# The moments of x3: statistics on VectorE, or a sum with the add and squares on ScalarE

## The chip, the cores and the metric

The kernel runs on one core of a Trainium2 chip. The metric is the time of one execution on the device, in microseconds (us). Before the change three runs took 5371.78, 5370.52 and 5360.73 us; the median is 5370.52.

## The reference

The input x is a batch of 16 images, each 16 channels of 256 x 256 pixels in fp32. Four layers follow each other, and each adds to its input a function of the group-normalised input (8 groups of 2 channels):

```
x = x + L0(gn(x))      # a circular 3x3 convolution over the 16 channels
x = x + L1(gn(x))      # small 3x3 convolutions, mish, an inverted product, a 3x3 convolution of 64 channels, a channel gate
x = x + L2(gn(x))      # a 16x16 mix of channels, leaky (0.1), then (y - min) / (max - min) per channel
x = x + L3(gn(x))      # gates by the sign of dot products with the other half's column sums
```

`gn` needs, for each channel pair, the mean and the variance of its input. What is called x3 here is the input of the fourth layer, the result of the third: x3 = x2 + (leaky(z) - min) / (max - min). Its moments (mean, and mean of squares) are what the change concerns.

## The kernel before

**Layout.** An image lies in SBUF in `xt` as 32 blocks of 8 rows: 128 partitions are 8 rows by 16 channels, a block is 256 columns wide. Two images fit. Work on an image goes by pairs of blocks, 16 pairs (`PAIRS`) of 128 x 512 elements. The kernel writes each engine's instructions by hand in order, with semaphores between the engines.

**The two phases.** `phases` (line 246) runs, for each image i, `features(i - 1, i, i + 1)` and then `middle(i, i + 1)`. In `features` TensorE computes the many small convolutions of layer 1 of image i, in 11 steps d (0 to 10, and one more to drain). Each step has three parts. Around them stand the third and fourth layer of the image before (t = i - 1), whose data are called "tail" in the code: the y pass of layer 3 in the steps 0 to 2, its group statistics in step 3, the gates in steps 4 and 5, and the output from step 6. `middle` holds layer 0 of the next image, the end of layer 1 and the first pass of layer 2. After the last image `late` does the tail alone, with no convolution beside it.

**The y pass.** For each pair k: TensorE multiplies x2 with the scaled weights into a PSUM bank (line 627, `layer2`); from pair 10 on only one bank is free for it, so that pair k + 1 waits for the eviction of pair k. ScalarE evicts it, scaled, into slot k % 4 of `yt` (line 739, `y_evicted`). VectorE applies leaky in place (line 929) and adds the result and a constant onto the pair in `xt` (line 935), which then holds x3. Between those two instructions, in the time in which the result of leaky settles, VectorE takes the statistics of the pair before it (line 932, BATCH_NORM_STATS). GpSimd sums the pairs of x3 into `acc` (line 369, `add_up`). Which pairs stand in which part of a step is in `Y_STEPS`: none, 0-1 and 2-3 in step 0; 4-5, 6-7 and 8-9 in step 1; 10-11, 12-13 and 14-15 in step 2.

**After it.** In step 3 VectorE takes the statistics of pair 15, aggregates all (line 822) and forms the mean and the mean of squares (line 940). TensorE averages them over groups (line 411, `group_stats`), behind a few matmuls of layer 1's last convolution (line 499).

**What stands around it on each queue.** ScalarE evicts, in each step, two halves of the bottom convolution into `fb` (line 691), the y pairs of part 0, two halves of the top convolution into `ft` (line 680), the y pairs of part 1, the reduced result into `qt` (line 699), and the y pairs of part 2. TensorE's last quarter of a part of convolutions (lines 425 and 452) needs the first of the two evictions. The eviction into `fb` also waits for the landing of the stores of `near_b` (line 362) made from that buffer two steps before. GpSimd's queue holds, in each step, the 16 loads of `rt` (line 350) for the step after, the stores of `near_b` for the step before, and then its sums (`ADD_STEPS`: pairs 0-2, 3-7, 8-12 and 13-15 in steps 0 to 3). So the loads of a step stand behind the sums of the step before it. VectorE's other work in a step is one product (line 843, `qt`) and one sum (line 848, `ti`).

Of the kernel before, what the change touches and what calls it, by code (L numbers as in the profile page):

```python
# [80 lines left out]
def build(nc, x, consts, n_scr, out):  # L81
# [7 lines left out]
    with ctx:  # L89
# [3 lines left out]
        def sem(name):  # L93
            return ctx.enter_context(nc.semaphore(name))
# [26 lines left out]
        expo = sb("expo", [P, 2])  # L121
        bnx, bn1, bn3 = (sb(n, [P, PAIRS, 6]) for n in ("bnx", "bn1", "bn3"))
        mvh, gsh, tvh = sb("mvh", [P, 2]), sb("gsh", [P, 4]), sb("tvh", [P, 4])
# [35 lines left out]
        chain = [sem("chain_head"), sem("chain_tail")]  # L159
        x_stats, x1_stats, x3_stats = sem("x_stats"), sem("x1_stats"), sem("x3_stats")  # L160
        stat_ready, group_ready, var_ready, rstd_ready = (
# [507 lines left out]
        def _(act):  # L669
# [64 lines left out]
            def y_evicted(t, k):  # L734
                if k == 0:
                    act.wait_ge(coef2_ready, t + 1)
                act.wait_ge(y_summed, t * PAIRS + k + 1)
                need(act, y_added, t * PAIRS + k + 1 - Y_SLOTS)
                nc.scalar.activation(yt[:, k % Y_SLOTS, :], psum[:, y_bank(k), :],  # L739
                                     ACT.Identity, scale=inv[:, :], bias=binv[:, :]).then_inc(y_used, 1)  # L740

            def out_half(t):
# [5 lines left out]
            def second(t, i, d, part):  # L748
                if t is not None:
                    for k in y_pairs(d, part):  # L750
                        y_evicted(t, k)
                    if d == 6 and part == 0:
                        out_half(t)
                outputs(i, PASSES[d, part])
# [37 lines left out]
            def late(t):  # L792
                for k in range(PAIRS):
                    y_evicted(t, k)
                out_half(t)

# [4 lines left out]
        def _(dve):  # L801
# [121 lines left out]
            def y_added_up(t, k):  # L923
                if k == 0:
                    dve.wait_ge(coef2_ready, t + 1)
                if k < PAIRS:
                    dve.wait_ge(y_used, t * PAIRS + k + 1)
                    y = yt[:, k % Y_SLOTS, :]
                    V.scalar_tensor_tensor(out=y, in0=y, scalar=0.1, in1=y, op0=ALU.mult, op1=ALU.max).then_inc(leaky_made, 1)  # L929
                if k > 0:  # L930
                    dve.wait_ge(y_added, t * PAIRS + k)
                    V.bn_stats(bn3[:, k - 1, :], blocks(t, 2 * (k - 1), 2)).then_inc(x3_stats, 1)
                if k < PAIRS:
                    dve.wait_ge(leaky_made, t * PAIRS + k + 1)
                    V.scalar_tensor_tensor(out=blocks(t, 2 * k, 2), in0=y.rearrange("p (b w) -> p b w", w=SIDE), scalar=cst[:, :],  # L935
                                           in1=blocks(t, 2 * k, 2), op0=ALU.add, op1=ALU.add).then_inc(y_added, 1)

            def y_moments(t):
                aggregate(TAIL, t, x3_stats, bn3, mvt[:, :])
                V.scalar_tensor_tensor(out=mvt[:, 1:2], in0=mvt[:, 0:1], scalar=mvt[:, 0:1], in1=mvt[:, 1:2],  # L940
                                       op0=ALU.mult, op1=ALU.add).then_inc(stat_ready[3], 1)

# [36 lines left out]
            def features(t, i, n):  # L979
                for d in range(STEPS + 1):  # L980
# [4 lines left out]
                    if t is not None:  # L985
                        for k in y_pairs(d, 0):
                            y_added_up(t, k)
                        if d == 3:
                            y_added_up(t, PAIRS)
                            y_moments(t)  # L990
                            y_groups(t)
# [55 lines left out]
            def late(t):  # L1047
                for k in range(PAIRS + 1):
                    y_added_up(t, k)
# [126 lines left out]
```

## Time and profile before

| | |
|---|---|
| median of three runs | 5370.52 us |
| the profiled execution | 5353.91 us, span 5352.1 us |
| mean granted clock of TensorE | 0.922 |
| TensorE busy | 4527.1 us (85%) |
| VectorE busy | 2492.8 us (47%) |
| ScalarE busy | 2081.6 us (39%) |
| GpSimd busy | 2539.4 us (47%) |

The span runs from the first to the last instruction that the profiler saw. Busy time says how long an engine had an instruction under way. The chain of waits says who held up whom: it goes back from the last instruction, at each step to what released it. The granted clock is a share of 2.4 GHz; a stretch at 0.50 is one at 1.2 GHz. Times in timelines are in us from the start of the span; in square brackets stands how long the engine was idle before the instruction and what ended that. In `PE L499`, PE is TensorE's matmul, L499 the line of the kernel. PEld is its weight load, ACT ScalarE, DVE VectorE, POOL GpSimd.

### The profile page before, as it was taken

How to read it: one execution, taken by the hardware profiler on the slowest of the kernel's cores; microseconds unless marked ns; L12 is line 12 of the kernel's file. 1: busy time of each engine (PE TensorE's matmuls, PEld its weight loads, DVE VectorE, ACT ScalarE, POOL GpSimd, SP SyncE). 2: the span in 40 equal slices, each digit the busy share in tenths (PEclk: the TensorE clock that was granted, in tenths of full speed). 3: DMA queues.
4: the chain of work that ended last, by engine and by line, in shares of the span. 5: the costliest groups of instructions: out<-in, count | busy, mean ns of one | idle time of the engine just before them, and what ended most of it. 6: DMA issues, size and time to landing. Idle time of an engine off the chain costs nothing.

```text
span 5352.1 us, 174570 instructions
## 1 busy us (share of the span) xinstructions
PE 4527.1 (85%) x78352; PEld 1748.1 (33%) x78352; DVE 2492.8 (47%) x4434; ACT 2081.6 (39%) x2465; POOL 2539.4 (47%) x4107
## 2 busy tenths in 40 slices
PE   4888979889798897989889798897988979888894
PEld 1332323333233332333323233332333323333231
DVE  1236353462634636454463544626345264453626
ACT  2334344342443434444333443424434344443432
POOL 3617356182552726437173461725527264371731
PEclk7999989999898998989989899998988989899896
DMA  4837648375583756848377483755837568474761
GB/s 120 182 97 185 191 120 200 110 174 163 139 209 98 170 151 160 219 99 195 110 178 189 119 211 107 169 161 138 212 94 163 159 159 212 97 181 118 181 170 32
DMA packets 592614, 821.64 MB, mean 154 GB/s; under 512 B 146752, under 2 KB 477312, under 8 KB 591872
## 3 DMA queue, kind: packets, MB, share of 16 engines
q0 software_dynamic: 222720, 471.08, 37.9%
q1 hardware_dynamic: 369152, 339.40, 22.8%
q8 instruction: 620, 10.16, 0.8%
q14 instruction: 122, 1.00, 0.1%
HBM read 400.40 MB, written 134.78 MB: 100 GB/s over the span
## 4 chain that ended last, share of the span: by engine, by line
PE 64%; DMA 7%; POOL 6%; SPq 6%; DVE 6%; issue 6%; ACT 5%; ACTq 0%; POOLq 0%; DVEq 0%
PE psum L499 23%; PE psum L452 16%; PE psum L616 8%; PE psum L425 8%; POOL rt L350 4%; PE psum L627 4%; SPq L312 3%; DMA near_b<-fb 3%; PE psum L437 3%; DMA normalised<-near_t 2%; POOL near_b L362 2%; ACT xt L720 1%; ACT near_t L789 1%; SPq L272 1%; DMA rt<-normalised 1%
## 5 line engine op out<-in xcount | busy, mean ns | idle before, releaser
L350 POOL DMA_DIRECT2D rt<-normalised x2688 | 1530.8, 574 | 499.9 <-DMA normalised<-near_t 267.8
L452 PE MATMUL psum<-ft,wab 32*32 32x512 f32 x33792 | 1612.4, 600 | 157.1 <-issue 102.5
L499 PE MATMUL psum<-near_t,w 128*32 128x512 f32 x5760 | 1461.9, 612 | 32.3 <-ACT psum L704 15.9
L499 PE MATMUL psum<-near_b,w 128*32 128x512 f32 x5664 | 1462.1, 613 | 6.7 <-issue 6.6
L425 PE MATMUL psum<-rt,w 30*32 30x512 f32 x11264 | 1025.8, 636 | 213.0 <-DMA rt<-normalised 160.8
L362 POOL DMA_DIRECT2D near_b<-fb x1056 | 579.8, 573 | 985.7 <-PE psum L499 941.6
L452 PEld LDWEIGHTS psum<-ft,wab 32*32 32x32 f32 x33792 | 711.8, 105 | 657.6 <-issue 526.3
L843 DVE TENSOR_TENSOR qt<-psum,qt 128x2048 f32<-128x2048 f32 (+1 forms) x176 | 385.9, 2192 | 872.7 <-PE psum L452 840.1
L848 DVE TENSOR_TENSOR ti<-psum,qt 128x2048 f32<-128x2048 f32 (+1 forms) x176 | 386.3, 2195 | 826.4 <-PE psum L452 698.1
L680 ACT ACTIVATE ft<-psum,bcol 128x1024 f32<-128x1024 f32 (+1 forms) x352 | 378.8, 1076 | 857.0 <-PE psum L425 857.0
L627 PE MATMUL psum<-xt,wls 128*128 128x512 f32 x1024 | 621.9, 717 | 95.3 <-ACT yt L739 61.9
L691 ACT ACTIVATE fb<-psum,bcol 128x1024 f32<-128x1024 f32 (+1 forms) x352 | 378.6, 1076 | 756.2 <-PE psum L425 638.7
L499 PEld LDWEIGHTS psum<-near_t,w 128*32 128x32 f32 x5760 | 320.0, 111 | 963.2 <-issue 872.2
L616 PE MATMUL psum<-xt,w0s 32*32 32x512 f32 x12192 | 463.9, 638 | 74.4 <-ACT xt L720 73.0
L699 ACT ACTIVATE qt<-psum,bcol 128x2048 f32<-128x2048 f32 (+1 forms) x176 | 332.7, 1890 | 313.8 <-PE psum L437 304.1
L425 PEld LDWEIGHTS psum<-rt,w 30*32 30x32 f32 x11264 | 241.8, 107 | 544.1 <-issue 257.8
L369 POOL TENSOR_TENSOR acc<-acc,xt 128x512 f32<-128x512 f32 x256 | 360.9, 1410 | 110.1 <-DVE xt L935 97.8
L704 ACT ACTIVATE psum<-psum,bcol 128x512 f32<-128x512 f32 x256 | 169.0, 660 | 584.7 <-PE psum L499 483.2
L627 PEld LDWEIGHTS psum<-xt,wls 128*128 128x128 f32 x1024 | 187.3, 215 | 518.3 <-issue 353.2
L929 DVE SCALAR_TENSOR_TENSOR yt<-yt 128x512 f32<-128x512 f32 x256 | 247.8, 968 | 200.1 <-ACT yt L739 198.2
L499 PEld LDWEIGHTS psum<-near_b,w 128*32 128x32 f32 x5664 | 307.1, 111 | 23.4 <-issue 21.3
L1019 DVE BATCH_NORM_STATS2 bn<-xt 128x6 f32<-128x512 f32 x256 | 158.1, 680 | 316.8 <-ACT xt L720 316.8
(122 smaller groups left out, 3736.0 us busy)
## 6 DMA issues: line engine op xcount, KB each, us to landing
rt<-normalised POOLq DMA_DIRECT2D x2688, 120.7 KB, 4.9
near_b<-fb POOLq DMA_DIRECT2D x1056, 128.0 KB
near_t<-ti SPq DMA_DIRECT2D x1040, 128.0 KB
xt<-x_dram SPq DMA_DIRECT2D x512, 128.0 KB
normalised<-near_t SPq DMA_DIRECT2D x496, 129.0 KB, 2.9
out_dram<-xt SPq DMA_DIRECT2D x496, 128.0 KB
out_dram<-xt SPq DMA_DIRECT2D x16, 112.0 KB
normalised<-near_t SPq DMA_DIRECT2D x16, 96.8 KB, 2.4
```

The source lines that it names most:

```text
L350: pool.dma_start(rt[32 * g:32 * g + 30, 2 * (t % 2) + s % 2, half, 0:GROUPS * PAD - 2], bass.AP(src.tensor, src.offset, [[ROW_N, 10], [1, ...
L362: pool.dma_start(near_b[:, at, 1:SIDE + 1], fb[t % 2][slot::4, :, s % 2, :]).then_inc(nb_loaded[t % 2], 16)
L369: nc.gpsimd.tensor_tensor(acc[:, :].rearrange("p (b w) -> p b w", w=SIDE), acc[:, :].rearrange("p (b w) -> p b w", w=SIDE), blocks(t, 2 * ...
L425: done = nc.tensor.matmul(psum[32 * g:32 * g + 32, a, 0:SIDE * n], w1[row:row + 30, kind, :], rt[row:row + 30, 2 * (t % 2):2 * (t % 2) + n ...
L452: done = nc.tensor.matmul(psum[32 * c:32 * c + 32, 4 + g, 0:SIDE * n], wab[32 * g:32 * g + 32, int(n == 1), part, dx, :], ft[t % 2][32 * g ...
L499: last = nc.tensor.matmul(bank[rows:rows + 32, :], w2[:, kind, tap, :], ring[:, at:at + 2, dx:dx + SIDE], start=(k == 0), stop=(k == TAPS ...
L616: last = nc.tensor.matmul(dst, weight, xt[row:row + 32, at:at + 2, dx:dx + SIDE], start=begin, stop=end)
L627: nc.tensor.matmul(psum[:, y_bank(k) if again else 2 + k % 2, :], wls[:, :], blocks(t, 2 * k, 2), start=True, stop=True).then_inc((z_summe ...
L680: nc.scalar.activation(ft[t % 2][:, 2 * turn:2 * turn + 2, 0:n, 1:SIDE + 1], psum[:, 0:2, 0:SIDE * n].rearrange("p a (s w) -> p a s w", w= ...
L691: nc.scalar.activation(fb[t % 2][:, 2 * turn:2 * turn + 2, 0:n, :], psum[:, 0:2, 0:SIDE * n].rearrange("p a (s w) -> p a s w", w=SIDE), AC ...
L843: V.tensor_tensor(product, src, product, ALU.mult).then_inc(ab_mult, 1)
L848: V.tensor_tensor(ti[:, :, 0:n, :], src, product, ALU.add).then_inc(ti_made, 1)
```

## The change

VectorE's statistics of x3 go, and with them the tile `bn3`. The add of line 935 also gives its sum over the pair, into a column of the new tile `ysum`. ScalarE gets a new instruction for each pair, `y_square`: the Square of the pair of x3, whose elements go into the slot of `yt` that the pair has left, and whose sum goes into a column of `ysq`. An eviction into a slot now also waits for the Square that used the slot before (`y_squared`). On ScalarE's queue the Squares of one part's pairs stand behind the evictions of the next part's; those of pairs 14 and 15 stand in part 0 of step 3. In `late` the Square of pair k - 2 stands behind the eviction of pair k. `y_moments` sums the 16 columns of each and divides by the number of elements, in three small instructions on VectorE. The add no longer has an instruction between it and leaky.

```diff
-        bnx, bn1, bn3 = (sb(n, [P, PAIRS, 6]) for n in ("bnx", "bn1", "bn3"))
+        bnx, bn1 = (sb(n, [P, PAIRS, 6]) for n in ("bnx", "bn1"))
+        ysum, ysq = sb("ysum", [P, PAIRS]), sb("ysq", [P, PAIRS])
...
@@ ScalarE
                 need(act, y_added, t * PAIRS + k + 1 - Y_SLOTS)
+                need(act, y_squared, t * PAIRS + k + 1 - Y_SLOTS)
                 nc.scalar.activation(yt[:, k % Y_SLOTS, :], psum[:, y_bank(k), :],
                                      ACT.Identity, scale=inv[:, :], bias=binv[:, :]).then_inc(y_used, 1)
+
+            def y_square(t, k):
+                act.wait_ge(y_added, t * PAIRS + k + 1)
+                nc.scalar.activation(yt[:, k % Y_SLOTS, :].rearrange("p (b w) -> p b w", w=SIDE), blocks(t, 2 * k, 2), ACT.Square,
+                                     accum_out=ysq[:, k:k + 1]).then_inc(y_squared, 1)
...
                     for k in y_pairs(d, part):
                         y_evicted(t, k)
+                    for k in y_pairs(*((d, part - 1) if part else (d - 1, PARTS - 1))):
+                        y_square(t, k)
...
             def late(t):
                 for k in range(PAIRS):
                     y_evicted(t, k)
+                    if k >= 2:
+                        y_square(t, k - 2)
+                y_square(t, PAIRS - 2)
+                y_square(t, PAIRS - 1)
                 out_half(t)
...
@@ VectorE
-                if k < PAIRS:
-                    dve.wait_ge(y_used, t * PAIRS + k + 1)
-                    y = yt[:, k % Y_SLOTS, :]
-                    V.scalar_tensor_tensor(out=y, in0=y, scalar=0.1, in1=y, op0=ALU.mult, op1=ALU.max).then_inc(leaky_made, 1)
-                if k > 0:
-                    dve.wait_ge(y_added, t * PAIRS + k)
-                    V.bn_stats(bn3[:, k - 1, :], blocks(t, 2 * (k - 1), 2)).then_inc(x3_stats, 1)
-                if k < PAIRS:
-                    dve.wait_ge(leaky_made, t * PAIRS + k + 1)
-                    V.scalar_tensor_tensor(out=blocks(t, 2 * k, 2), in0=y.rearrange("p (b w) -> p b w", w=SIDE), scalar=cst[:, :],
-                                           in1=blocks(t, 2 * k, 2), op0=ALU.add, op1=ALU.add).then_inc(y_added, 1)
+                dve.wait_ge(y_used, t * PAIRS + k + 1)
+                y = yt[:, k % Y_SLOTS, :]
+                V.scalar_tensor_tensor(out=y, in0=y, scalar=0.1, in1=y, op0=ALU.mult, op1=ALU.max).then_inc(leaky_made, 1)
+                dve.wait_ge(leaky_made, t * PAIRS + k + 1)
+                V.scalar_tensor_tensor(out=blocks(t, 2 * k, 2), in0=y.rearrange("p (b w) -> p b w", w=SIDE), scalar=cst[:, :],
+                                       in1=blocks(t, 2 * k, 2), op0=ALU.add, op1=ALU.add, accum_out=ysum[:, k:k + 1]).then_inc(y_added, 1)
...
             def y_moments(t):
-                aggregate(TAIL, t, x3_stats, bn3, mvt[:, :])
-                V.scalar_tensor_tensor(out=mvt[:, 1:2], in0=mvt[:, 0:1], scalar=mvt[:, 0:1], in1=mvt[:, 1:2],
-                                       op0=ALU.mult, op1=ALU.add).then_inc(stat_ready[3], 1)
+                dve.wait_ge(y_added, (t + 1) * PAIRS)
+                V.reduce_sum(mvt[:, 0:1], ysum[:, :], AX.X)
+                dve.wait_ge(y_squared, (t + 1) * PAIRS)
+                link(TAIL, V.reduce_sum(mvt[:, 1:2], ysq[:, :], AX.X))
+                V.tensor_scalar(mvt[:, :], mvt[:, :], 1.0 / (PIXELS // BLOCK), None, ALU.mult).then_inc(stat_ready[3], 1)
```

## Rows read from the trace of the kernel before

**Rows 1.** The page: shares of the chain that ended last, by engine.

```profile
PE 64%; DMA 7%; POOL 6%; SPq 6%; DVE 6%; issue 6%; ACT 5%; ACTq 0%; POOLq 0%; DVEq 0%
```

**Rows 2.** Timeline, last image: start us, length us, engine, line, [idle before].

```profile
5270.97 0.68 DVE L929 SCALAR_TENSOR_TENSOR yt<-yt 128x512 f32<-128x512 f32 x1
5271.19 1.50 POOL L369 TENSOR_TENSOR acc<-acc,xt 128x512 f32<-128x512 f32 x1 [0.69 <-DVE xt L935]
...
5271.57 0.68 DVE L932 BATCH_NORM_STATS2 bn<-xt 128x6 f32<-128x512 f32 x1
5272.18 1.06 DVE L935 SCALAR_TENSOR_TENSOR xt<-yt,cst,xt 128x512 f32<-128x512 f32 x1
...
5273.16 0.68 DVE L929 SCALAR_TENSOR_TENSOR yt<-yt 128x512 f32<-128x512 f32 x1
```

**Rows 3.** Chain of waits, seventh image: start us, us, what held it.

```profile
2381.14 0.60 DVE bn L932
2381.74 0.66 DVE xt L935
...
2382.53 1.50 POOL acc L369
...
2396.88 5.77 DMA near_b<-fb
...
2431.84 0.61 DVE bn L932
```

**Rows 4.** Timeline of TensorE, same image: its three pauses.

```profile
2404.01 0.99 PE L452 MATMUL psum<-ft,wab 32*32 32x512 f32 x1 [3.46 <-ACT fb L691]
...
2421.30 1.13 PE L627 MATMUL psum<-xt,wls 128*128 128x512 f32 x2 [1.82 <-ACT yt L739]
...
2433.47 0.58 PE L411 MATMUL psum<-mvt,avg 128*128 128x2 f32 x4 [2.08 <-DVE mvt L940]
```

**Rows 5.** Timeline of ScalarE, same image, step 2.

```profile
2411.15 1.11 ACT L680 ACTIVATE ft<-psum,bcol 128x1024 f32<-128x1024 f32 x1 [0.43 <-PE psum L425]
...
2418.61 1.97 ACT L699 ACTIVATE qt<-psum,bcol 128x2048 f32<-128x2048 f32 x1 [0.44 <-PE psum L437]
```

**Rows 6.** Stretches: A:B, us, busy of PE, PEld, DVE, ACT, POOL, PEclk, DMA.

```profile
458.94:480.97 22.03, 17.12 (x275) 5.89 (x289) 20.43 (x23) 10.79 (x11) 21.63 (x29) 1.00 0.67 163
778.76:806.38 27.62, 22.80 (x275) 6.93 (x289) 21.21 (x23) 10.90 (x11) 27.22 (x40) 0.75 0.63 163
...
sum 371.60, PE 299.74 PEld 95.59 DVE 307.69 ACT 163.27 POOL 365.10; mean PE 19.98 PEld 6.37 DVE 20.51 ACT 10.88 POOL 24.34
...
2426.00:2434.00 8.00, 5.92 (x136) 2.77 (x120) 5.17 (x7) 2.23 (x2) 7.40 (x14) 1.00 0.77 184
...
2433.47:2439.47 6.00, 6.00 (x132) 3.19 (x132) 0.66 (x5) 1.11 (x1) 4.05 (x8) 0.72 0.96 208
```

**Rows 7.** Groups by shape: xcount | busy us, mean ns | idle before, releasers.

```profile
L962 DVE SCALAR_TENSOR_TENSOR yt<-xt,gm,vs 128x256 f32<-128x256 f32 x512 | 212.8, 480 | 1.2
...
L782 ACT ACTIVATE xt<-xt,ad 128x512 f32<-128x512 f32 x256 | 185.0, 805 | 2.4 <-DVE ad L881 2.4
...
L704 ACT ACTIVATE psum<-psum,bcol 128x512 f32<-128x512 f32 x256 | 169.0, 660 | 584.7 <-PE psum L499 483.2 <-PE psum L496 90.9 <-PE psum L503 10.6
...
L704 ACT ACTIVATION_READ_ACCUMULATOR psum<-psum,bcol 128x1 f32 x256 | 49.4, 193 | 0.0
...
L962 DVE DVE_READ_ACCUMULATOR yt<-xt,gm,vs 128x1 f32 x512 | 41.7, 81 | 0.0
...
L822 DVE BATCH_NORM_AGGREGATE mvt<-bn 128x2 f32<-128x96 f32 x16 | 9.4, 588 | 0.6
...
L672 ACT ACT_TABLE_LOAD x1 | 1.3, 1283 | 13.2 <-POOL near_b L332 13.2
```

**Rows 8.** Timeline of VectorE and of GpSimd, same image, beside little else.

```profile
2381.66 0.73 DVE L935 SCALAR_TENSOR_TENSOR xt<-yt,cst,xt 128x512 f32<-128x512 f32 x1
...
2379.39 1.20 POOL L369 TENSOR_TENSOR acc<-acc,xt 128x512 f32<-128x512 f32 x1 [0.69 <-DVE xt L935]
```

More of the change, by code:

```diff
@@ L159, in build @@
         chain = [sem("chain_head"), sem("chain_tail")]
-        x_stats, x1_stats, x3_stats = sem("x_stats"), sem("x1_stats"), sem("x3_stats")
+        x_stats, x1_stats, y_squared = sem("x_stats"), sem("x1_stats"), sem("y_squared")
         stat_ready, group_ready, var_ready, rstd_ready = (
@@ L988, in features @@
                         if d == 3:
-                            y_added_up(t, PAIRS)
                             y_moments(t)
@@ L1047, in late @@
             def late(t):
-                for k in range(PAIRS + 1):
+                for k in range(PAIRS):
                     y_added_up(t, k)
```

## The prediction

> **What bounds the kernel now.** I read the page's chain of waits first. TensorE holds 64% of it, and DMA, GpSimd, SyncE's queue, VectorE and ScalarE share the rest at 5 to 7% each [rows 1]. So VectorE's total of busy time decides nothing. A change on VectorE and ScalarE counts only where the chain passes through them, or where it makes TensorE pause. Four places touch the moments of x3. I looked at them in the timeline and in the chain of the seventh image (the one that starts at 2364 us), and then counted how often each recurs.
>
> First, the last image has no convolution beside it. There the x3 loop itself is the chain, with a period of 5273.16 - 5270.97 = 2.19 us per pair of blocks [rows 2].
>
> Second, in the other fifteen images the chain of the first steps runs from leaky through the statistics of the pair before (0.60), the add (0.66) and GpSimd's sum (1.50). Then come GpSimd's loads of rt and stores of near_b, whose landing lets ScalarE evict fb [rows 3]. TensorE, ahead by then, idles 3.46 us for that eviction [rows 4].
>
> Third, in step 2 ScalarE has almost no room. It idles 0.43 us before ft L680 and 0.44 us before qt L699 [rows 5], and TensorE waits 1.82 us for the y eviction behind that qt [rows 4].
>
> Fourth, the group matmul L411 waits 2.08 us for the moments [rows 4].
>
> A fifth thing is the clock. From the eviction of fb in step 2 to that in step 3, an image takes 22.03 us at granted clock 1.00 and 27.62 at 0.75. The fifteen stretches sum to 371.60, which is 371.60 - 15 x 22.03 = 41 us above fifteen undisturbed ones [rows 6]. The clock is at its lower level (1.2 of 2.4 GHz) for part of 13 of them. In the seventh image it fell after the pause of 3.46 us. After L411's pause of 2.08 us it is at 0.72 over 6 us; after the pause of 1.82 us it stayed at 1.00 [rows 4, 6]. L411's fall stands in 14 of the 15 images (fifteen stretches of 6 us like the last of rows 6, one of them at 1.00).
>
> **The change, part by part.** Removed are 256 BATCH_NORM_STATS of 0.68 us [rows 2], 16 aggregates of 0.59 and a small multiply-add [rows 7]. VectorE is free of 256 x 0.68 = 174 us, nearly all beside other work. Added are 256 accumulator reads on VectorE (0.081 each [rows 7]), 256 Squares with a read-out on ScalarE, and 48 small reductions and scalings.
>
> *Price of a Square.* No row shows one. The nearest is Mish with accumulated output on as many elements, 0.660 + 0.193 for the read. Back-to-back activations overlap by about 0.08 (the group L782 has mean 0.805 but 185.0/256 = 0.723 each) [rows 7]. Two such overlaps leave 0.69; I take 0.70 per Square and 1.40 per pair of Squares. Ends: 0.58 with the read hidden (0.66 - 0.08), 1.00 with the slower L782 and nothing overlapping (0.805 + 0.193). An added instruction cannot be below nothing.
>
> *Price of the accumulated add.* L962 takes 0.480 on half as many elements, and its read starts before its end, about 0.07 more per instruction than without one; ends 0 and 0.16 (two reads' worth).
>
> *Step A, steps 0 and 1.* The statistics between leaky and add go (-0.60). The add must then wait for the leaky result, some 0.12 later than back-to-back, and its own result is some 0.03 to 0.07 later: I take -0.45 for GpSimd's sum, its loads, the landing and fb. Two Squares stand before fb of step 1 and two behind each later pair of evictions. They hold TensorE up by 1.0 us early on, but this comes out of its 3.46 us of slack, which drops to 3.46 - 0.45 - 1.0 = 2.0. If a Square costs 1.00, the slack is about 1 us and still covers. -0.45 x 15 = -6.8.
>
> *Step B, step 2.* Squares 8 and 9 stand before ft L680: 1.40 less 0.43 idle is 0.97, of which TensorE feels 0.55, since it reaches the matmuls that need ft 0.4 later. Seven of the fifteen stretches have a mean clock under 0.9; there TensorE takes longer and ScalarE idles longer, and I count nothing. So +0.55 x 8 images = +4.4. Squares 10 and 11 stand before qt L699: 1.40 - 0.44 = +0.95, and the y eviction behind it, which TensorE already waits for, is late by all of it. +0.95 x 15 = +14.3. The pause of 1.82 becomes 2.7. With a Square at 1.00 the two cost +0.6 more each, at 0.58 some 0.25 less.
>
> *Step C, step 3.* After VectorE's qt L843 came the last statistics (0.61 [rows 3]), the aggregate 0.59 and the multiply-add with its gaps, 1.6 us in all. Now Squares 14 and 15 run on ScalarE beside L843 and end about 0.3 after it. Two sums and a scaling of some 0.17 to 0.2 follow in part behind. 0.8 instead of 1.6: -0.8 x 15 = -12. L411's pause becomes 2.08 - 0.95 + 0.15 = 1.3. If the Squares are slow, half of this gain goes.
>
> *Step D, the last image.* The obvious sum is 16 x 0.60 = -9.6. I don't take it, for a reason that the rows show. The add is 1.06 here and 0.73 in a place where GpSimd has nothing to add; the sum on GpSimd is 1.50 here and 1.20 nearly alone [rows 2, 8]; leaky (0.60 to the next start) plus add (0.98) plus the part of statistics under which GpSimd's sum runs fill the 2.19 exactly [rows 2]. The statistics lay in the shadow of GpSimd's sum, which VectorE's two-input instructions must take turns with. Take the statistics away and the add waits for that sum. I take 0 for the loop, +1.1 for the accumulator reads (16 x 0.07), -0.3 for the tail, together +1. Ends: -9 and +4 (the evictions now also wait behind Squares).
>
> The Trainium skill, SBUF — State Buffer, Who interferes with whom, says that a VectorE instruction with two SBUF inputs and a GpSimd instruction that reads SBUF exclude each other for a whole instruction. By that rule the loop stays at 2.19 and the image gains nothing; the stretched add of 1.06 agrees. Without it the gain would be 9.6.
>
> *Step E, the clock.* The pause before fb shrinks from 3.46 to about 2.0: low stretches after it, worth 41 us in all, become fewer; I take a quarter, -10 (ends 0 and -41). The pause before the y eviction grows from 1.82 to 2.7 and should now bring the clock down as the one of 2.08 does. One such fall costs about 1.5 us (0.72 instead of 1.00 over 6 us is 1.7 of full-speed work): +20 (ends 0 and +35). L411's pause shrinks to 1.3 and its fall, 1.5 x 14 = 21, goes in two images of three: -14 (ends 0 and -21).
>
> **The sum.** -6.8 + 18.7 - 12 = 0 from steps A to C, +1 from D, -4 from E: -3 us. The profiled execution took 5353.9 (span 5352.1); it would take 5351. The median of the runs shown is 5370.5, 16.6 above it, so I forecast 5367 for the median.
>
> **Rivals.** *1, faster.* The clock decides, and both shrunken pauses fall below what brings it down: -41 and -21, against +10 to +20 for the grown one: about -45, 5325. For it: the stretches depend on the clock alone (22.03 at 1.00, 27.62 at 0.75). Against: L411's pause of 2.08 us brings it down, and 2.0 is close to that.
>
> *2, slower.* ScalarE's queue becomes the bound in step 2. Place: the two Squares before qt L699. From 0.44 us per pair of Squares on, each further 0.1 costs 1.5 us over fifteen images. At 0.90 per Square steps A to C come to +14 (qt +6, ft +3, moments +4, rounded), the pause there brings the clock down in every image (+22), while the fall after fb stays: +14 + 22 + 1 - 5 = +32, 5402. For it: both gaps in front are only 0.43 and 0.44 us. Against: the moments get shorter in the same image.
>
> *3, the loop of the last image loses its 9.6.* Alone it moves my sum to -14. Against it is the stretched add.
>
> *4, Square is not in the loaded function table.* One load took 1.283 us [rows 7], and some 16 would be needed per image: +300. The page of before shows one load for Mish, Identity, Relu and Copy together, so cheap functions come with it. The Trainium skill, ScalarE: Activation LUTs, Table sets: the hidden batching unit, says cheap functions stand in every set; by it nothing is loaded. No row shows Square.
>
> **How the numbers follow.** No measurement of this kernel tells less than 0.2% (10.7 us) from nothing. My forecast, -3 with its own range of -11 to +11, has 0.34; rival 1 with all between -11 and -45 has 0.33; rival 2 with +11 to +50 has 0.29; rival 3 0.03, rival 4 0.01. Hence faster 0.36, same 0.34, slower 0.30. The range runs from 5330 to 5402, which leaves out about a tenth on either side.
>
> **What would show it.** Step A: fb of step 2 starts 0.4 to 0.5 us earlier after the first leaky, and TensorE's pause before it is near 2.0. Step B: no idle time before L680 and L699 in step 2; a y eviction wait near 2.7. Step C: L411 waits 1.3. Step D: a period of 2.2 to 2.3 per pair, add near 1.1 plus a read. Step E: the granted clock of the same fifteen stretches, and of the 6 us behind L411. I am wrong if the loop's period falls to 1.6, if a Square takes over 0.9, or if the fifteen stretches' clock changes alike in all.

## The result and the profile after

The changed kernel took 5307.41 us (median of four runs, 5298.32 to 5341.85) and the kernel before, run beside it, 5371.15 (5360.73 to 5378.75): ratio 0.9894, 95% interval [0.9845, 0.9944]. A second set of six runs gave 0.992 [0.9899, 0.994], or 43 us of 5374. The prediction said 5367 within 5330 to 5402. It was wrong: the kernel became some 0.8 to 1% faster, and its 5307.41 lies below the range. Every ratio here is taken against the old kernel run in the same set.

The profiled execution of the changed kernel took 5315.67 us, span 5313.9, granted clock 0.924. The two profiles differ by 38 us. That of before was quick for its kernel (5353.9, 17 under the median) and that of after 8 slow for its own.

On the page of after, the chain that ended last, which answers to [rows 1]. TensorE holds 63% instead of 64, VectorE 4% instead of 6, GpSimd 9 instead of 6:

```profile
PE 63%; POOL 9%; SPq 7%; DMA 6%; issue 6%; ACT 5%; DVE 4%; ACTq 0%; POOLq 0%; DVEq 0%
```

The timeline of after (start us, us, engine, line, [idle before]): first the seventh image, which answers to [rows 4, 5], then the last one, which answers to [rows 2]:

```profile
2395.00 1.03 PE L453 MATMUL psum<-ft,wab 32*32 32x512 f32 x1 [3.09 <-ACT fb L692]
...
2403.47 0.62 ACT L746 ACTIVATE yt<-xt 128x512 f32<-128x512 f32 x1
2403.99 0.19 ACT L746 ACTIVATION_READ_ACCUMULATOR yt<-xt 128x1 f32 x1
2404.25 1.11 ACT L681 ACTIVATE ft<-psum,bcol 128x1024 f32<-128x1024 f32 x1
...
2411.48 0.62 ACT L746 ACTIVATE yt<-xt 128x512 f32<-128x512 f32 x1
...
2412.09 0.62 ACT L746 ACTIVATE yt<-xt 128x512 f32<-128x512 f32 x1
2412.61 0.19 ACT L746 ACTIVATION_READ_ACCUMULATOR yt<-xt 128x1 f32 x1
2412.71 1.95 ACT L700 ACTIVATE qt<-psum,bcol 128x2048 f32<-128x2048 f32 x1
...
2415.38 2.07 PE L628 MATMUL psum<-xt,wls 128*128 128x512 f32 x2 [2.49 <-ACT yt L741]
...
2425.02 2.29 DVE L856 TENSOR_TENSOR qt<-psum,qt 128x2048 f32<-128x2048 f32 x1 [5.24 <-PE psum L453]
2427.23 0.16 DVE L948 TENSOR_REDUCE mvt<-ysum 128x1 f32<-128x16 f32 x1
2427.43 0.17 DVE L950 TENSOR_REDUCE mvt<-ysq 128x1 f32<-128x16 f32 x1
2427.64 0.17 DVE L951 TENSOR_SCALAR mvt<-mvt 128x2 f32<-128x2 f32 x1
...
2427.95 0.58 PE L412 MATMUL psum<-mvt,avg 128*128 128x2 f32 x4 [1.09 <-DVE mvt L951]
...
5236.21 0.68 DVE L941 SCALAR_TENSOR_TENSOR yt<-yt 128x512 f32<-128x512 f32 x1
5236.43 1.50 POOL L370 TENSOR_TENSOR acc<-acc,xt 128x512 f32<-128x512 f32 x1 [0.70 <-DVE xt L943]
5236.93 1.55 DVE L943 SCALAR_TENSOR_TENSOR xt<-yt,cst,xt 128x512 f32<-128x512 f32 x1
5238.41 0.08 DVE L943 DVE_READ_ACCUMULATOR xt<-yt,cst,xt 128x1 f32 x1
5238.41 0.68 DVE L941 SCALAR_TENSOR_TENSOR yt<-yt 128x512 f32<-128x512 f32 x1
```

The reader is to see five things. Before ft L681 and before qt L700 ScalarE has no idle time left (0.43 and 0.44 before). Two Squares with their reads take 1.23 us (2411.48 to 2412.71), or 0.61 each. The wait for the y eviction grew from 1.82 to 2.49, and that for the group matmul shrank from 2.08 to 1.09. The moments are ready 0.50 us behind the qt product (2427.31 to 2427.81), and the matmul follows at 2427.95. In the last image the statistics are gone, the add has grown from 1.06 to 1.55, and the period is 5238.41 - 5236.21 = 2.20 us, as before.

In the groups by shape of after the new instructions have these prices (columns as in [rows 7]):

```profile
L943 DVE SCALAR_TENSOR_TENSOR xt<-yt,cst,xt 128x512 f32<-128x512 f32 x256 | 285.9, 1117 | 9.1
...
L746 ACT ACTIVATE yt<-xt 128x512 f32<-128x512 f32 x256 | 158.0, 622 | 5.3 <-DVE xt L943 5.2
L746 ACT ACTIVATION_READ_ACCUMULATOR yt<-xt 128x1 f32 x256 | 49.5, 193 | 0.0
...
L943 DVE DVE_READ_ACCUMULATOR xt<-yt,cst,xt 128x1 f32 x256 | 20.6, 80 | 0.0
```

And the stretches of after, with the columns of [rows 6]: a mixed one, the one at full clock, the sum of the fifteen, and the 6 us behind L412 in the seventh image:

```profile
451.98:481.43 29.45, 23.96 (x275) 7.11 (x289) 17.88 (x22) 14.46 (x24) 28.55 (x41) 0.71 0.64 159
...
3040.13:3062.85 22.72, 17.12 (x275) 5.46 (x289) 18.82 (x22) 14.22 (x24) 22.25 (x30) 1.00 0.65 159
...
sum 404.97, PE 323.07 PEld 97.64 DVE 276.30 ACT 215.97 POOL 396.76; mean PE 21.54 PEld 6.51 DVE 18.42 ACT 14.40 POOL 26.45
...
2427.95:2433.95 6.00, 5.97 (x140) 2.88 (x140) 1.61 (x6) 2.08 (x2) 0.38 (x1) 1.00 0.30 90
```

From fb to fb the fifteen stretches are not shorter but 33 us longer (404.97 against 371.60). The gain stands elsewhere: the clock behind the group matmul is 1.00 in all fifteen images, where it was 0.72 or lower in fourteen.

To place it I cut each of the fifteen images at the same events and took the means (us per image; "low" is the time at 1.2 GHz). The events are the start of the first y eviction, the starts of the evictions into fb of steps 2 and 3, the start of the group matmul, and the instruction on VectorE that makes the y pass's constant from the next image's minimum and maximum. Between that one and the next first y lie some 10 to 11 us that stand in no column. The last column is the last image from that instruction to the end:

```
                first y   fb step 2   fb step 3  group matmul   low,      low,      last
                to fb 2   to fb 3     to group   to next image  fb2-fb3   6 behind  image
before            28.22     24.78       7.09       251.97        6.78      3.53      90.4
before, again     28.22     25.51       7.09       252.54        8.87      3.70      90.6
after             27.57     27.00       6.11       249.11       10.47      0.00      91.3
after, again      27.78     25.65       6.12       251.59        7.69      0.00      91.6
no_squares        27.99     25.96       5.99       251.51        9.54      0.00      90.5
squares_added     28.27     26.60       7.09       251.48        9.78      3.41      92.5
fill_l411         28.25     24.87       7.63       251.85        6.80      0.00      89.1
moments_late      27.41     26.79       7.02       251.27        9.10      2.50      92.1
late_filled       27.36     25.05       6.93       250.56        5.69      0.00      92.2
squares_spread    27.32     24.82       6.11       249.88        6.14      0.00      91.3
spread_again      27.41     26.05       6.12       250.47        9.56      0.00      91.4
fill_fb_y         27.66     26.13       6.11       250.64        1.77      0.00      91.5
spread_fill       27.45     22.75       6.01       249.94        0.62      0.00      91.6
```

Columns one and three repeat to 0.2 and 0.01 us between profiles of one kernel. Column two does not: the same code gave 24.78 and 25.51, and 27.00 and 25.65. The single profile of after was unlucky there. Column four moves as well: 251.97 and 252.54 before, but 249.11 and 251.59 after, which is 37 us over fifteen images for the same code. Up to the next eviction into fb it repeats (14.88 and 15.00 before, 13.29 and 13.30 after); what varies comes later in the image.

### The profile page after: what moved, and what is told of

Its sections match the earlier page's. It is cut to its first block, busy times and chain, and to the rows that moved or that the text cites. A ratio compares the mean times of both kernels' runs of the same rounds, so it can differ in the third digit from the quotient of the medians.

```text
span 5313.9 us, 175113 instructions
## 1 busy us (share of the span) xinstructions
PE 4521.8 (85%) x78352; PEld 1732.5 (33%) x78352; DVE 2393.7 (45%) x4450; ACT 2230.4 (42%) x2977; POOL 2543.8 (48%) x4107
## 4 chain that ended last, share of the span: by engine, by line
PE 63%; POOL 9%; SPq 7%; DMA 6%; issue 6%; ACT 5%; DVE 4%; ACTq 0%; POOLq 0%; DVEq 0%
PE psum L500 23%; PE psum L453 15%; PE psum L617 8%; PE psum L426 7%; POOL rt L351 5%; PE psum L628 4%; SPq L313 3%; PE psum L438 3%; DMA near_b<-fb 2%; POOL near_b L363 2%; SPq L292 2%; DMA normalised<-near_t 2%; POOL acc L370 2%; SPq L273 2%; ACT xt L721 1%
## 5 line engine op out<-in xcount | busy, mean ns | idle before, releaser
L453 PE MATMUL psum<-ft,wab 32*32 32x512 f32 x33792 | 1588.4, 588 | 150.8 <-issue 103.2
L426 PE MATMUL psum<-rt,w 30*32 30x512 f32 x11264 | 1012.8, 632 | 204.3 <-DMA rt<-normalised 157.8
L453 PEld LDWEIGHTS psum<-ft,wab 32*32 32x32 f32 x33792 | 697.9, 103 | 648.3 <-issue 515.1
L628 PE MATMUL psum<-xt,wls 128*128 128x512 f32 x1024 | 635.2, 730 | 106.1 <-ACT yt L741 73.6
L681 ACT ACTIVATE ft<-psum,bcol 128x1024 f32<-128x1024 f32 (+1 forms) x352 | 378.6, 1076 | 757.3 <-PE psum L426 754.2
L700 ACT ACTIVATE qt<-psum,bcol 128x2048 f32<-128x2048 f32 (+1 forms) x176 | 332.3, 1888 | 289.7 <-PE psum L438 289.6
L721 ACT ACTIVATE xt<-psum,nb 128x1024 f32<-128x1024 f32 x128 | 135.9, 1113 | 416.4 <-PE psum L617 313.2
```

The costliest lines, as they stand in the source:

```text
L426: done = nc.tensor.matmul(psum[32 * g:32 * g + 32, a, 0:SIDE * n], w1[row:row + 30, kind, :], rt[row:row + 30, 2 * (t % 2):2 * (t % 2) + n ...
L453: done = nc.tensor.matmul(psum[32 * c:32 * c + 32, 4 + g, 0:SIDE * n], wab[32 * g:32 * g + 32, int(n == 1), part, dx, :], ft[t % 2][32 * g ...
L628: nc.tensor.matmul(psum[:, y_bank(k) if again else 2 + k % 2, :], wls[:, :], blocks(t, 2 * k, 2), start=True, stop=True).then_inc((z_summe ...
L681: nc.scalar.activation(ft[t % 2][:, 2 * turn:2 * turn + 2, 0:n, 1:SIDE + 1], psum[:, 0:2, 0:SIDE * n].rearrange("p a (s w) -> p a s w", w= ...
```

## The experiments

**The changed and the old kernel again.** No edit.

> The changed kernel once more, for a second profile. Theory P (the pauses): what repeats in every execution is the pause of L411 (near 1.1 us instead of 2.08), no fall of the clock behind it (fifteen stretches of 13.3 us from L411 to the next fb instead of 14.9) and fb of step 2 some 0.6 us earlier; together about -3.2 us per image, -48 in all. The stretch between the fb of step 2 and that of step 3 is a matter of luck: its low clock varies from execution to execution by 20 us or more. Rival Q (nothing but noise beyond the instructions): the ratio lies near 0.995 (-25 us), and the profile of before happened to be a quick one. P expects a ratio of 0.988 to 0.992.

> The kernel before once more, for a second profile. Theory P: the stretches that follow from the instructions alone come again as in the first: 7.1 us from fb of step 3 to L411, 14.9 from L411 to the next fb. The stretch between the fb of steps 2 and 3 differs from image to image and between the two profiles by 1 us or more on average (24.8 in the first), and so does what lies behind step 4. Rival Q (the profiles differ only where the code does): all mean stretches within 0.2 us of the first profile.

Measured: the changed kernel 5334.63 (5313.51 to 5344.59, six runs) against 5374.47 (eleven), the ratio of 0.992 above, at the upper edge of theory P's 0.988 to 0.992; the old one 5368.99 in one execution, clock 0.92, with 25.51 from fb to fb where the first profile had 24.78. Windows of the changed kernel, again: its sum from fb to fb, and a group matmul:

```profile
sum 384.71, PE 303.20 PEld 94.84 DVE 268.08 ACT 215.86 POOL 376.97; mean PE 20.21 PEld 6.32 DVE 17.87 ACT 14.39 POOL 25.13
...
2438.67:2444.67 6.00, 5.96 (x140) 2.87 (x140) 1.61 (x6) 2.08 (x2) 0.94 (x2) 1.00 0.40 105
```

The sum of before, again:

```profile
sum 382.58, PE 311.18 PEld 97.68 DVE 311.14 ACT 163.41 POOL 375.53; mean PE 20.75 PEld 6.51 DVE 20.74 ACT 10.89 POOL 25.04
```

So the sum moves by 20 us in the changed kernel and by 11 in the old one without a change of code. In two pairs of profiles the change costs 33.4 and 2.1 us there, 17.7 on average.

**Is it the clock behind L411?** The old kernel, with six unused matmuls where TensorE would wait for the moments:

```diff
+            def fill(bank, n):
+                for _ in range(n):
+                    nc.tensor.matmul(psum[:, bank, 0:SIDE], avg[:, 0, :], avg[:, 0:2, :], start=True, stop=True)
...
             def groups_y(t):
+                fill(3, 6)
```

> The kernel before, with six matmuls more in front of TensorE's wait for the moments of x3 (their result is not used), about 1.7 us of work inside the pause of 2.08 us. Nothing else is shorter: the moments come as late as before. Theory P: the clock does not fall behind L411, the stretch to the next fb goes from 14.9 to 13.3 us in all images, -24 us in all, ratio 0.9955. Rival R (the gain comes from the moments being ready earlier, the clock only goes along): no change or slower by the matmuls, ratio 1.000 to 1.002.

Measured: 5340.59, ratio 0.9942 [0.9923, 0.9962]. The windows of this kernel: the sum from fb to fb is that of before (373.05 against 371.60), and behind the group matmul, in 15 of 15 images, the clock is 1.00:

```profile
sum 373.05, PE 300.31 PEld 95.62 DVE 310.11 ACT 163.24 POOL 366.73; mean PE 20.02 PEld 6.37 DVE 20.67 ACT 10.88 POOL 24.45
...
2446.08:2452.08 6.00, 5.89 (x141) 2.80 (x139) 1.69 (x6) 2.16 (x3) 3.86 (x7) 1.00 0.88 206
```

The fill makes the group matmul itself 0.54 us later (7.63 against 7.09), and the kernel is still 31 us faster (20 to 41 by the interval). From the group matmul to the next eviction into fb it takes 13.20 us instead of 14.88; -1.68 + 0.54 is -1.14 per image or -17 us, so the rest of the 31 is not placed. The old kernel was losing much of what the change brings to one fall of the clock in 14 of its 15 images.

**The moments made late again.** The changed kernel with two reductions of no use in front of the last:

```diff
+                V.reduce_sum(dots[:, 0:1], yt[:, 0, :], AX.X)
+                V.reduce_sum(dots[:, 1:2], yt[:, 1, 0:SIDE], AX.X)
                 link(TAIL, V.reduce_sum(mvt[:, 1:2], ysq[:, :], AX.X))
```

> The changed kernel with two reductions more on VectorE (512 and 256 elements, into places that are written again later) between the two sums of the moments: the moments come about 1 us later, as before the change, and the pause of L411 goes from 1.1 back to about 2.1 us. Theory P (the clock falls after the longer pause, and half of the gain is that fall): +1.0 us for the wait and +1.6 for the fall, +2.6 per image, +39 us in all against the changed kernel. Rival R (the wait alone counts): +15 us.

And the same with four unused matmuls in that pause:

> The kernel with the late moments, and four matmuls whose result is not used in front of TensorE's wait for them (about 1.7 us of work in a pause of 2.1). Theory P: no fall of the clock behind L411, so +15 us against the changed kernel, 24 us less than with the late moments alone. Rival R: the same as with the late moments alone.

Measured: 0.9972 [0.9949, 0.9996] (5341.21, twelve runs) and 0.9927 [0.9902, 0.9952] (5313.69, six runs). In the timeline of the late kernel the pause is back at 2.01:

```profile
2436.31 0.58 PE L412 MATMUL psum<-mvt,avg 128*128 128x2 f32 x4 [2.01 <-DVE mvt L953]
```

Its windows behind the group matmul show the low level in 11 of 15 images; here one of each kind, the seventh image and the third:

```profile
1137.42:1143.42 6.00, 5.97 (x140) 2.87 (x140) 1.61 (x6) 2.08 (x2) 1.70 (x4) 1.00 0.63 144
...
2436.31:2442.31 6.00, 6.00 (x132) 3.18 (x132) 0.65 (x5) 1.12 (x1) 0.89 (x2) 0.72 0.42 112
```

With the fill the moments come just as late (6.93 against 7.02 us behind fb) but no image shows the low level:

```profile
2417.59:2423.59 6.00, 6.00 (x141) 2.91 (x140) 1.57 (x6) 2.04 (x2) 4.31 (x8) 1.00 0.91 219
```

By the ratios the delay costs 28 us (0.9972 against 0.992, from two sets; 39 were expected), and filling gives 24 back (0.9972 against 0.9927, one set), as theory P said. By the table the wait itself is 0.9 x 15 = 13.5 us and the fall 2.50 us of low level, half of it lost, x 15 = 19. Both say that the fall is more than half. The intervals of late and filled overlap by a hair (0.9949 and 0.9952), so the size is less sure than the direction.

**What the Squares cost.** Two kernels: the changed one without Squares, whose `ysq` is a constant, so that the variance of x3 isn't computed, and the old one with the Squares added beside its statistics:

```diff
-                    for k in y_pairs(*((d, part - 1) if part else (d - 1, PARTS - 1))):
-                        y_square(t, k)
...
+            V.memset(ysq[:, :], 2048.0)
```

> The changed kernel without the Squares on ScalarE: the sum of squares is a constant, so the variance of x3 is not computed. It shows what the Squares cost. Theory P: step 2 gets back its 0.67 us per image at full clock and the pause of 2.5 us goes back to 1.8, so the stretch from fb of step 2 to fb of step 3 is 22.0 to 24 us on average instead of 27.0; against the changed kernel -15 to -45 us. But the pause before fb of step 2 grows again, since TensorE is not held up in steps 0 and 1. Rival S (the Squares are free, the clock in this stretch is luck): within 8 us of the changed kernel.

```diff
# the kernel before
                 need(act, y_added, t * PAIRS + k + 1 - Y_SLOTS)
+                need(act, y_squared, t * PAIRS + k + 1 - Y_SLOTS)
...
+                    for k in y_pairs(*((d, part - 1) if part else (d - 1, PARTS - 1))):
+                        y_square(t, k)
```

> The kernel before, with the Squares of the changed kernel in the same places on ScalarE beside VectorE's statistics, which stay; nobody uses their sums. It is the Squares' cost alone. Theory B (step B of the prediction): the stretch between the fb of step 2 and that of step 3 becomes longer by 0.7 us per image at full clock, the pause at the y eviction grows from 1.8 to 2.5 us, and nothing is gained elsewhere: +10 us if that pause leaves the clock alone, +30 if it brings it down each time (what the prediction took). My present reading of the two profiles after is the former, ratio 1.002 to 1.004.

Measured: without Squares 5320.44, 0.9887 [0.9866, 0.9907], which is 0.33% below the changed kernel of the same set (0.992), some 18 us with intervals that overlap. The stretch from fb to fb took 25.96 us, more than the 22 to 24 expected, although the y pause is back at 1.82: what is left goes with the clock (9.54 us at the low level). Squares added to the old kernel: 5364.09, 1.002 [1.000, 1.004], at most 21 us. In its windows none of the stretches from fb to fb has a clock of 1.00, and the fall behind L411 stays (all fifteen like this one), so the gain of the change is not in the Squares:

```profile
sum 398.91, PE 317.27 PEld 97.00 DVE 317.06 ACT 215.82 POOL 390.18; mean PE 21.15 PEld 6.47 DVE 21.14 ACT 14.39 POOL 26.01
...
2447.98:2453.98 6.00, 6.00 (x132) 3.13 (x132) 0.66 (x5) 1.12 (x1) 0.38 (x1) 0.72 0.29 94
```

**The pauses before fb and before the y eviction.** The changed kernel with eight unused matmuls before the one and six before the other:

```diff
                     if last_turn:
+                        if (d, part) == (2, 0) and i > 0:
+                            pe.wait_ge(y_used, (i - 1) * PAIRS + 9)
+                            fill(2, 8)
                         conv1_ready(i, d, half, 1)
...
                     for k in y_pairs(d, part):
+                        if k == 15:
+                            fill(2, 6)
                         layer2(t, k, 1)
```

> The changed kernel with matmuls whose result is not used in two pauses of TensorE: eight in front of its wait for fb of step 2 (pause of 1.7 to 4.0 us) and six in front of the wait for the y eviction of pair 14 (2.5 us). Theory P: these pauses bring the clock down; filled, the low clock of 10.5 us per image in the stretch from fb of step 2 to fb of step 3 goes, the stretch falls from 27.0 to 22.7 us, -40 to -65 us in all, ratio to the kernel before 0.977 to 0.982. Rival R (the clock falls for another reason, such as what the matmuls draw): the stretches stay near 27 and the time is the same or worse than that of the changed kernel.

Measured: 5302.97, 0.9868 [0.984, 0.9895], short of the expected 0.977 to 0.982. The low time from fb to fb went from 10.47 to 1.77 us per image, but the stretch only from 27.00 to 26.13, since eight matmuls take too long: 3.72 to 5.41 us over the fifteen images. In seven of them they begin only 1.07 to 2.10 us after the eviction into fb has begun. The first matmul that reads ft behind it (L453 of the changed kernel) starts up to 6.43 us after the start of that eviction, where the changed kernel has 1.26 in every image. Two of the fills:

```profile
2402.73 3.72 PE L411 MATMUL psum<-avg 128*128 128x256 f32 x16
...
2728.24 4.34 PE L411 MATMUL psum<-avg 128*128 128x256 f32 x16
```

**Squares at other places.** Squares 8 and 9 go between the evictions of pairs 10 and 11, Squares 10 and 11 between those of 12 and 13, where ScalarE waits for TensorE; directly before ft and qt stands an eviction:

```diff
+ACT_Y = {(0, 1): [(0, 0), (0, 1)], ...
+         (2, 0): [(0, 10), (1, 8), (1, 9), (0, 11)], (2, 1): [(0, 12), (1, 10), (1, 11), (0, 13)],
+         (2, 2): [(0, 14), (1, 12), (0, 15), (1, 13)], (3, 0): [(1, 14), (1, 15)]}
...
+                    for y, k in ACT_Y.get((d, part), ()):
+                        (y_evicted, y_square)[y](t, k)
```

> The changed kernel with another order of ScalarE's queue in step 2: Squares 8 and 9 between the evictions of pairs 10 and 11, Squares 10 and 11 between those of 12 and 13, 12 between 14 and 15, 13 behind 15, where ScalarE idles 1.2 us each time for the single PSUM bank. Theory B: the waits in front of ft and qt in step 2 come back, the y eviction's pause goes from 2.5 to 1.8 us, the stretch at full clock from 22.7 to 22.0 us: -10 us against the changed kernel, ratio to before 0.988 to 0.990. Rival S (the Squares cost nothing there): no difference.

> The spread Squares once more, beside the filled version on the same chip, so that the two are compared fairly. Ratio to before 0.985 to 0.989 by every theory.

Measured: 0.9866 [0.9843, 0.9889] and, the same kernel in another set, 0.9893 [0.9866, 0.992]. The windows of the first show its stretch at full clock, and the sum:

```profile
450.95:472.98 22.03, 17.12 (x275) 5.89 (x289) 17.94 (x21) 14.44 (x23) 21.63 (x29) 1.00 0.64 164
...
sum 372.32, PE 298.82 PEld 95.69 DVE 286.78 ACT 218.05 POOL 365.57; mean PE 19.92 PEld 6.38 DVE 19.12 ACT 14.54 POOL 24.37
```

The stretch at full clock is back at the 22.03 of before, and the y pause at 1.82 in all images of both profiles: this order takes the whole of step B away, 0.69 us per image or 10 us. Whether the total is below that of the changed kernel the intervals don't settle (0.9866 and 0.9893 against 0.992 and 0.9894).

**Both together.** That order with four, three and two unused matmuls in the three pauses (before fb, before the wait for the y eviction of pair 14, before the group matmul):

> The kernel with the Squares spread over ScalarE's idle places, and matmuls whose result is not used in TensorE's three pauses: four in front of its wait for fb of step 2 (1.8 of 1.7 to 3.3 us), three in front of the y eviction of pair 14 (1.3 of 1.8), two in front of L411 (0.9 of 1.1). Theory P: the low clock left between the fb of steps 2 and 3 (6.1 us per image) mostly goes, the stretch comes from 24.8 towards 22.0 us: -25 to -40 us against the spread Squares alone, ratio to before 0.980 to 0.983. Rival R (with a fill as long as the pause, TensorE arrives late as often as the clock is saved): the same time as the spread Squares alone, 0.985 to 0.988.

Measured: 5260.99 us (5246.06 to 5269.16, five runs) against 5364.65, ratio 0.9805 [0.9778, 0.9833], clock 0.934. It computes all of the reference and beats both kernels: 104 us below the old one, and 0.9 to 1.2% below the changed one (0.9805 against 0.9894 and 0.992). Its windows: twelve of fifteen stretches are within 0.7 us of the undisturbed 22.03, and their sum:

```profile
2359.91:2381.95 22.04, 18.42 (x282) 7.03 (x295) 17.95 (x20) 14.45 (x24) 21.64 (x29) 1.00 0.65 163
...
sum 341.28, PE 295.57 PEld 114.52 DVE 274.11 ACT 216.71 POOL 335.05; mean PE 19.70 PEld 7.63 DVE 18.27 ACT 14.45 POOL 22.34
```

**The loop of the last image.** The changed kernel, in whose last image GpSimd doesn't sum x3 (the gates of that image are not computed):

```diff
             def late(t):
+                nc.gpsimd.memset(acc[:, :], 0.0).then_inc(acc_added, 1)
                 for k in range(PAIRS):
-                    add_up(t, k)
+                    pool.wait_ge(acc_added, t * (PAIRS + 1) + k + 1)
+                    pool.wait_ge(y_added, t * PAIRS + k + 1)
+                    nc.gpsimd.memset(acc[:, 0:1], 0.0).then_inc(acc_added, 1)
```

> The changed kernel, where in the last image GpSimd does not sum the pairs of x3 (it only writes zeros into one column, so the gates of the last image are wrong). It tests why the x3 loop of the last image kept its period of 2.19 us although 0.60 us of VectorE's work went. Theory D (VectorE's add must take turns with GpSimd's sum): the add goes from 1.55 to about 0.8 us and the period to about 1.45 us, until the evictions of pairs 10 to 15 set the end with 2.0 or 2.9 us each. Rival E (ScalarE's Square, which waits for the add, holds the loop): the period stays at 2.19.

Measured, one execution: 5295.24 us, and the last image took 81.2 us instead of 91.3. Its timeline, where L944 is leaky and L946 the add:

```profile
5220.22 0.69 DVE L944 SCALAR_TENSOR_TENSOR yt<-yt 128x512 f32<-128x512 f32 x1
5220.94 0.75 DVE L946 SCALAR_TENSOR_TENSOR xt<-yt,cst,xt 128x512 f32<-128x512 f32 x1
5221.62 0.08 DVE L946 DVE_READ_ACCUMULATOR xt<-yt,cst,xt 128x1 f32 x1
5221.62 0.69 DVE L944 SCALAR_TENSOR_TENSOR yt<-yt 128x512 f32<-128x512 f32 x1
```

Without GpSimd's sum the add takes 0.75 instead of 1.55 and the period is 1.40 instead of 2.20 (1.99 in the last pairs, where the evictions set it). GpSimd's instruction was what stretched it, and ScalarE's Squares, which stand there as before, did not hold the loop.

## Why the prediction was wrong

**Step A** was right in kind and small. The first y eviction to fb of step 2 got shorter by 0.65 us in one pair of profiles and 0.44 in the other (28.22 to 27.57 and 27.78), where -0.45 was forecast: -7 to -10 us. But the pause before fb, which was to shrink from 3.46 to 2.0, shrank to 3.09 in the seventh image; over fifteen it went from means of 3.35 and 3.29 to 2.69 and 2.96. That is by as much as fb came earlier, so the 1.0 us by which two Squares early on were to hold TensorE up does not show. Without Squares (no_squares) the pause is 3.47 for an fb that comes at 27.99; by that they hold TensorE up by 0.3 us or so.

**Step B** was right in place and too dear. Both idle gaps are gone and the y pause grew by 0.67, not by 0.95, because a Square holds ScalarE for 0.61 and not 0.70: 2 x 0.61 = 1.22, less the gap of 0.44 is 0.78, and 0.67 of it arrived. At full clock the stretch grew from 22.03 to 22.72, so nothing is left for the part before ft, for which I counted 4.4 us. The whole step is 0.69 x 15 = +10 us, not +18.7. That the place of the Squares is this cost is shown by squares_spread, which has them elsewhere and 22.03 again.

**Step C** was right: -0.97 us per image (7.09 to 6.11 and 6.12) for -0.8, in sum -14.6 for -12. The pause is 1.09 for 1.3.

**Step D** was right in the main thing, that the loop gains nothing, and its +1 was in part luck. The add lengthened into the room of the statistics, the period stayed, and the last image took 91.3 and 91.6 us for 90.4 and 90.6. But the +1 is made up otherwise than I said. From the first leaky to the last it took 33.97 us instead of 32.25, and in no_squares 32.37. So the accumulator reads, +1.1 in my sum, cost 0.1, and the evictions behind the Squares, to which I gave nothing (only the end of +4), cost 1.6: the last three periods are 2.31, 2.95 and 2.94 us, where those of before are 2.19. There leaky waits for evictions that come 2.94 apart:

```profile
5256.04 0.78 ACT L741 ACTIVATE yt<-psum,binv,inv 128x512 f32<-128x512 f32 x1 [1.56 <-PE psum L628]
...
5258.98 0.78 ACT L741 ACTIVATE yt<-psum,binv,inv 128x512 f32<-128x512 f32 x1 [1.55 <-PE psum L628]
```

From the last leaky to the group matmul it took 3.23 us instead of 4.02, -0.8 for my -0.3. The rival with -9.6 fell with late_no_sum, which shows the stretching by its removal.

By the rule of the Trainium skill, SBUF — State Buffer, Who interferes with whom, the two instructions exclude each other for a whole instruction. The trace agrees in part: the add ends 0.55 us after the sum and takes 0.75 alone. Leaky, the sum and the add take 0.68, 1.20 and 0.75 by themselves, 2.63 one after the other, and the period is 2.20, so some 0.4 us of them overlap.

**Step E** is the step that failed, in all three of its terms; the errors of the last two nearly cancel. The fall of the clock behind L411 was to go "in two images of three", -14. It went in all. From the group matmul to the next eviction into fb, 14.88 and 15.00 us became 13.29 and 13.30: -1.6 to -1.7 per image, or -24 to -26. I had the price of a fall right (1.5) and hedged on whether the pause of 1.3 would still cause one. After pauses of 0.96 to 1.22 there, none of the 90 images of after, after again, no_squares, fill_fb_y, squares_spread and spread_again shows the low level. With this pause at 2.01 11 of 15 do, and at 2.08 (both profiles of before, and squares_added) 43 of 45.

The second term was the y pause: growing from 1.82 to 2.7 it "should now bring the clock down as the one of 2.08 does", +20. I had looked at a single image, the seventh, in which the clock stayed up after 1.82. Counted over all images it fell there in 4 and 6 of 15 in the two profiles of before, in 8 of no_squares, and in 4 and 10 of squares_spread and its repeat: 32 of 75 at 1.82. At 2.49 it fell in 10 and 3 of after and its repeat, and in 6 of squares_added: 19 of 45. That is 43% and 42%. With the other kernels it is 37 of 90 at 1.82 (fill_l411 has 5) and 35 of 90 at 2.49 (moments_late 11, late_filled 2, late_no_sum 3). So the longer pause brought no more falls, and a term of +20 had no ground; the counts of single profiles at one length run from 2 to 11. The timeline of after above shows one fall (the matmul behind the pause takes 2.07); the repeat of the same kernel shows the same pause without one:

```profile
2427.36 1.13 PE L628 MATMUL psum<-xt,wls 128*128 128x512 f32 x2 [2.49 <-ACT yt L741]
```

The third term, -10 for fewer low stretches behind fb, did not come either: the clock fell there in 14 and 13 of the fifteen images, as before (13 and 15). The +20 and the -10 were both wrong and together +10, close to the +7 that was measured for them; that is luck.

Put together by what was measured: A -8, B +10, C -14.6, D +1, E -25 behind L411 and, with the two-profile means of the stretches (excess over undisturbed ones 41 and 52 us before, 64 and 44 after), +7 for the rest of the clock: about -30 us. The two ratios say -43 (interval -32 to -54) and -57 (-30 to -83). What is missing, 13 us for -43 and 27 for -57, is not placed. It may be the chance that moves columns two and four, but no run shows it. By the -30 alone the kernel would have taken some 5341 us, inside my range, and the second set's median of 5334.63 lies inside it too. So two terms were mis-sized most. Of the distance between forecast (-3) and sum (-30), 11 are the falls behind L411 (-14 in the forecast, -25 measured), 9 the price of the Squares in step B (+18.7 and +10), 3 step C, 3 the clock behind the fb and y pauses, and 1 step A.

Rival 1 came nearest in time (5325), by half of its mechanism: the fall after L411 went, the one after fb did not. Rival 2 named the right place, but the Square was cheap. The function table wasn't loaded again: the changed kernel has one load of 1.283 us, like the old one.

What stays open: what decides, at equal pauses, whether the clock falls from fb to fb, and what moves column four. The first moves a single execution by some 20 us, the second by up to 37, and neither column can be read from one profile.

## What to carry to other kernels

Read a wait's cost together with the granted clock behind it: here a wait that ended 0.97 us sooner was worth 1.6 us more in clock. Count a clock effect over every recurrence before pricing it, and where it is nearly always there at one length and never at another, price it whole instead of at a fraction. Where a pause in front of TensorE can't be removed, a few unused matmuls that fit into it (2 to 6 here, not 8) are a cheap repair, and an added instruction belongs where its engine idles anyway, not in front of an eviction for which TensorE waits.

## What the hardware showed that I had not expected

- The length of a pause alone doesn't decide. At 2.08 us in front of L411 the clock fell in 43 of 45 images, at the longer 2.49 us in front of the y matmul in 35 of 90.
- Two to four unused matmuls in pauses whose means are 1.1 to 2.7 us kept TensorE at 2.4 GHz from fb to fb in nearly all images (0.62 us of low time per image in spread_fill, 6.14 and 9.56 in the same order without them). They are worth 0.9% of the kernel in the set that has both (0.9805 against 0.9893), and 0.6% against the other set's 0.9866.
- A Square of 128 x 512 with accumulated output costs 0.62 us and a read of 0.19, yet a pair of them holds ScalarE for 1.23: the read starts before the end of the Square (2403.99 for one that ends at 2404.09), and the next instruction before the end of the read (2412.71 for one that ends at 2412.80).
- VectorE's add ended 0.55 us after GpSimd's sum (5236.43 + 1.50 = 5237.93, and 5236.93 + 1.55 = 5238.48) where it takes 0.75 alone: most of it, but not all, ran behind the sum.
